# The fourteen middle pairs of a perceiver layer's batches: a loop over them, or a program written out

## The chip, the cores and the metric

One NeuronCore of one Trainium2 chip runs the whole kernel in one launch. The metric is device time in microseconds, from launch to end on that core; lower is better. The kernel is written in Bass: each of the five engines (TensorE, VectorE, ScalarE, GpSimd and SyncE, which issues transfers) has a program of its own, and semaphores order them among each other. In the profile's rows the engines are PE (its weight loads are PEld), DVE, ACT, POOL and SP.

## The reference

32 batches of 64 query rows of width 256 (x) attend over 1601 context rows of width 256, with 16 heads of 16; then they attend among themselves, and a mixture of experts follows. Each of the three is added to x. All is float32.

```
x = x + cross_attention(layernorm(x), ctx, ctx)     # Wq, Wk, Wv, Wo with biases; softmax over 1601 keys
x = x + self_attention(layernorm(x))                # causal, 64 keys
x = x + moe(layernorm(x))                           # 8 experts, top 2 of a softmax router, capacity 320 each,
                                                    # silu(x @ w_gate.T) shared, w_down per expert
```

An expert counts its tokens in the order of the batches, so the experts' part of a pair of batches needs a running count of all pairs before it.

## The kernel before

A *step* is one batch's cross attention; a *pair* is two steps (the first with c = 0, the second with c = 1), because two batches of 64 rows fill 128 partitions for what follows. What follows cross attention (its output projection, self attention, the experts) is the *tail* of a pair, and runs a pair later, woven into the steps of the next pair.

A step goes over 13 tiles of 128 context rows (the last has 65). SLOTS (line 82) lists by tile what TensorE does in order: S0 and S1 are the scores of the tile for eight heads each (lines 977 and 978), PV the product of exponentials and values of the tile before (line 994); K, A and V prepare the *next* batch meanwhile: keys of a group of four tiles (line 919), scores of those keys that only serve the row maxima (A, line 959; VectorE reduces them in line 697), and values (line 919). M, XT and Q turn maxima and prepare the queries of the batch after the next. T is a place for one piece of the tail (T_SLOT, line 115), and D0 to D2 are places where other engines take up parts that were put off (PUT_OFF, line 117). The maxima of the last group are taken over padded columns (66 a batch, cols_of, line 138), in both kernels.

GpSimd cuts each context group in two parts (lines 477 and 479: a rounded part and what is left), and makes the reciprocal roots of the norms (line 482). ScalarE takes exponentials (line 562) and copies keys out of PSUM (line 574); VectorE makes their remainders (line 687), the reductions and most of the tail; the first norm of the tail is applied by VectorE in line 764 (xn2), put off to the fourth tile of a first step. SyncE moves keys and queries to the layout that the scores want (line 363) and loads context (line 393).

The same function runs on every engine (`run`, line 277): two steps that only prepare, the two steps of pair 0, then a loop over pairs 1 to 14, then the two steps of the last pair, then the tail of the last pair alone. In the loop i is a register: semaphore values to wait for, and addresses of transfers in DRAM, are worked out from it by register instructions, on every engine. The steps ahead of the loop and behind it have a Python integer for b, and the same code then gives constants; `isinstance(b, int) and b == 0` tells the very first batch, which needs no wait for a batch before it.

Of the kernel before, what the change touches and what calls it, by code (L numbers as in the profile page):

```python
# [32 lines left out]
P = 128  # L33
# [109 lines left out]
def build(nc, a, out):  # L143
    with ExitStack() as ctx:
# [132 lines left out]
        def run(eng, step, tail_only, begin):  # L277

            begin()
            step(eng, -2, 0, None, main=False, prep=False, qprep=True, tail=False)  # L280
            step(eng, -1, 1, None, main=False, prep=True, qprep=True, tail=False)
            step(eng, 0, 0, 0, main=True, prep=True, qprep=True, tail=False)
            step(eng, 1, 1, 0, main=True, prep=True, qprep=True, tail=False)
            with eng.Fori(1, BP - 1) as i:
                step(eng, i * 2, 0, i, main=True, prep=True, qprep=True, tail=True)
                step(eng, i * 2 + 1, 1, i, main=True, prep=True, qprep=True, tail=True)
            step(eng, B - 2, 0, BP - 1, main=True, prep=True, qprep=False, tail=True)
            step(eng, B - 1, 1, BP - 1, main=True, prep=False, qprep=False, tail=True)
            tail_only(BP - 1)
# [20 lines left out]
        def _(sp):  # L310
# [20 lines left out]
            def step(sp, b, c, i, main, prep, qprep, tail):  # L331
                if qprep:
                    if main or prep:
                        sp.wait_ge(q_filled, b * 2 + 3)
                    sp.dma_start(xq[:], xr[bass.ds(b * TQ + 2 * TQ, TQ), :]).then_inc(xq_in, 16)
                if prep:
                    stack_q(sp, b + 1, 1 - c, main)
                    load_ctx(sp, b + 1, 3)
                    stack_k(sp, b + 1, 0, main)
                if main and isinstance(b, int) and b == 0:  # L340
                    late_weights(0)
                if qprep:
                    load_ctx(sp, b + 2, 0)
                if prep:
                    stack_k(sp, b + 1, 1, main)
                if main and isinstance(b, int) and b == 0:
                    late_weights(1)
                if qprep:
                    load_ctx(sp, b + 2, 1)
                if prep:  # L350
                    stack_k(sp, b + 1, 2, main)
                if main and isinstance(b, int) and b == 0:
                    late_weights(2)
                if qprep:
                    load_ctx(sp, b + 2, 2)
                if prep:
                    stack_k(sp, b + 1, 3, main)
                if main and isinstance(b, int) and b == 0:
                    late_weights(3)

            def move(sp, dst, src, done):
# [3 lines left out]
            def stack_q(sp, b, c, main):  # L365
                sp.wait_ge(q_cut_step, b * 4 + 4)
                apart(sp)
                if main and not (isinstance(b, int) and b == 1):
                    sp.wait_ge(scores_ready, b * TILES - TILES)
                for hf in range(2):  # L370
                    rows, own = slice(hf * HR, (hf + 1) * HR), slice(hf * HB * TQ, (hf + 1) * HB * TQ)
                    move(sp, q_pair[c][0:HR, :, hf], q_hi[rows, :, own], q_in)
                    move(sp, q_pair[c][HR:P, :, hf], q_hi[rows, :, own], q_in)
                    move(sp, q_max[c][0:HR, :, hf], q_lo[rows], q_in)
# [12 lines left out]
                    move(sp, k_one[0:HR, :, hf, cols], k_hi[gr % 2][rows, :, 0:n], k_in[gr])  # L387

            def load_ctx(sp, b, gr):
                if not (isinstance(b, int) and b == 0 and gr == 0):  # L390
                    sp.wait_ge(ctx_cut, b * GROUPS + gr)
                n = min(GROUP * P, S - gr * GROUP * P)
                sp.dma_start(ctx_raw[:, :, 0:n],
                             ctx_t[bass.ds(b * C, C), gr * GROUP * P:gr * GROUP * P + n]
                             .rearrange("(k p) s -> p k s", p=P)).then_inc(ctx_in, 16)

            def tail_only(p):
# [8 lines left out]
        def _(pool):  # L406
# [35 lines left out]
            def cut_q(b):  # L442

                v = b * 4
                pool.wait_ge(q_drained, b * 2 + 2)
                if not (isinstance(b, int) and b == 0):
                    pool.wait_ge(q_cut_step, v)
                    pool.wait_ge(q_in, b * MOVES)
                    pool.wait_ge(a_filled, b * A_USES)
                apart(pool)  # L450
                g.tensor_copy(qT_hi[:], qT[:]).then_inc(q_cut_step, 1)
                pool.wait_ge(q_cut_step, v + 1)
                spread(q_hi, qT_hi[:].bitcast(F32), head_mask).then_inc(q_cut_step, 1)
                g.tensor_tensor(qT_lo[:], qT[:], qT_hi[:].bitcast(F32), ALU.subtract).then_inc(q_cut_step, 1)
                pool.wait_ge(q_cut_step, v + 3)
                spread(q_lo, qT_lo[:], block_mask).then_inc(q_cut_step, 1)
# [8 lines left out]
            def cut_ctx(b, c, gr):  # L465

                n = cols_of(gr)
                pool.wait_ge(ctx_in, (b * GROUPS + gr + 1) * 16)

                if gr >= 2:  # L470
                    pool.wait_ge(v_filled, b * V_USES + 2 * gr - 2)
                elif not (isinstance(b, int) and b == 0):
                    pool.wait_ge(v_filled, b * V_USES - 1 + gr)
                src = ctx_raw[:, :, 0:n]
                hi, lo = ctx_hi[gr % 2][:, :, 0:n], ctx_lo[gr % 2][:, :, 0:n]
                apart(pool)
                g.tensor_copy(hi, src).then_inc(ctx_hi_made, 1)  # L477
                pool.wait_ge(ctx_hi_made, b * GROUPS + gr + 1)
                g.tensor_tensor(lo, src, hi.bitcast(F32), ALU.subtract).then_inc(ctx_cut, 1)  # L479
# [57 lines left out]
        def _(act):  # L537
# [10 lines left out]

            def load_res(act, p):

                act.dma_start(x_res[:], xr[bass.ds(p * P, P), :]).then_inc(res_in, 16)

            def store(act, p):
                tail_wait(act, "dve", "y7", p)
                act.dma_start(outr[bass.ds(p * P, P), :], y_sb[:]).then_inc(out_done, 16)

            def exp_tile(b, c, t):
                par, r = (c + t) % 2, rows_of(t)
                act.wait_ge(scores_ready, b * TILES + t + 1)
                if not (isinstance(b, int) and b == 0 and t < 2):  # L560
                    act.wait_ge(pv_done, b * TILES + t - 1)
                s.activation(probs[par][0:r, :], s_ps[par][0:r].rearrange("p a n -> p (a n)"),  # L562
                             ACT.Exp).then_inc(probs_ready, 1)

            def k_part(b, gr, m):

                n = cols_of(gr)
                if m == 0:
                    if gr >= 2:
                        act.wait_ge(k_in[gr - 2], b * MOVES + MOVES)  # L570
                    elif not (isinstance(b, int) and b == 0):
                        act.wait_ge(k_in[gr + 2], b * MOVES)
                act.wait_ge(k_filled, b * 8 + gr * 2 + m + 1)
                s.activation(k_hi[gr % 2][:, m, 0:n],  # L574
# [90 lines left out]
        def _(dve):  # L665
# [64 lines left out]

            def q_part(b):
                dve.wait_ge(q_filled, b * 2 + 2)
                if not (isinstance(b, int) and b == 0):
                    dve.wait_ge(q_cut_step, b * 4)
                for m in range(KC):
                    ins = v.tensor_scalar(qT[:, m, :], yz_ps[YZ[("Q",)]][:, m * TQ:(m + 1) * TQ],
# [115 lines left out]
            def step(dve, b, c, i, main, prep, qprep, tail):  # L852
# [19 lines left out]
                        for n in tail_of_slot(c, t):  # L872
                            tail_part(n, i - 1)
                if main:
                    if c == 0 and not (isinstance(i, int) and i == 0):
                        tail_wait(dve, "pe", "p_turned1", i - 1)
                    copy_o(b, c, i)

# [10 lines left out]
        def _(pe):  # L889
# [8 lines left out]
            def yz_free(it, b):  # L898

                n = YZ_ORDER.index(it)  # L900
                if isinstance(b, int) and b == -2:
                    return
                if n < 2:
                    pe.wait_ge(q_drained, b * 2 + n + 3)
# [58 lines left out]
            def scores(b, c, t, m):  # L963

                par, r = (c + t) % 2, rows_of(t)
                if m == 0:
                    if t == 0:
                        pe.wait_ge(q_in, b * MOVES + MOVES)
                        pe.wait_ge(max_rows_made, b * 2 + 2)
                    if t % GROUP == 0:  # L970
                        pe.wait_ge(k_in[t // GROUP], b * MOVES + MOVES)
                    if not (isinstance(b, int) and b == 0 and t < 2):
                        pe.wait_ge(probs_ready, b * TILES + t - 1)
                cols = slice(t * P, t * P + r)
                for hf in range(2):
# [6 lines left out]
            def pv(b, c, t):  # L982
# [2 lines left out]
                pe.wait_ge(probs_ready, b * TILES + t + 1)  # L985
                if t == 0:
                    pe.wait_ge(v_copied, b * V_USES + V_USES)
                    if not (isinstance(b, int) and b == 0):
                        pe.wait_ge(o_copied, b)
                for gr in range(4):  # L990
                    for j in range(4):
# [115 lines left out]
            def step(pe, b, c, i, main, prep, qprep, tail):  # L1107
                if main and c == 0:

                    last_x[0] = lambda: pe.wait_ge(v_copied, b * V_USES + V_USES)  # L1110
                    if isinstance(b, int) and b == 0:
                        pe.wait_ge(ones_set, 3)
                for t, it in pieces():
                    if it in (S0, S1) and main:
# [22 lines left out]
                            tail_part(n, i - 1)  # L1137
                if main:
                    pv(b, c, TILES - 1)
                if isinstance(b, int) and b == 1:  # L1140
                    pe.wait_ge(tail_weights_in, 16 * N_TAIL_WEIGHTS)

            def tail_only(p):
# [38 lines left out]
```

## Time and profile before

| what | value |
|---|---|
| time before, median of 3 runs | 2433.81 us (2431.44 to 2435.19) |
| the profiled execution | 2432.66 us, span 2430.9 us |
| TensorE matmuls busy | 2210.1 us, 91% of the span |
| VectorE, ScalarE, GpSimd busy | 45%, 34%, 24% |
| mean granted TensorE clock | 0.956 of full speed |
| transfers | 252.78 MB, of them 3.82 MB and 0.63 MB on two queues of instructions |

### The profile page before, as it was taken

To read this page: it belongs to the slowest core of one execution; us is meant where nothing else is said; L and a number is where in the kernel's file an instruction comes from. 1 tells how busy PE (TensorE), PEld (TensorE's weight loads), DVE (VectorE), ACT (ScalarE), POOL (GpSimd) and SP (SyncE) were. 2 spreads that over 40 slices of the span, in tenths; PEclk is the share of its full clock that TensorE was granted. 3 is DMA by queue.
4 is the path that set the end of the run, shared out by engine and by line. 5 is a ranking of instruction groups with operands and counts; after the bars stand their busy time and mean duration, and the time that the engine had idled before them with its cause. 6 is when DMAs were issued, how large, how long until landed. Compare 5 with 4: busy or idle time off the path is not lost.

```text
span 2430.9 us, 63979 instructions
## 1 busy us (share of the span) xinstructions
PE 2210.1 (91%) x25152; PEld 1760.8 (72%) x25152; DVE 1105.6 (45%) x2244; ACT 836.9 (34%) x1140; POOL 595.1 (24%) x562
## 2 busy tenths in 40 slices
PE   5999989899898998989999898998999989899985
PEld 4777867677776877867678676876868778677753
DVE  4434534455353454534445343553544545344522
ACT  3333423243332433423333242433424334243420
POOL 3222223222222321223222222221223222132100
PEclk9999999999999999999999999999999999999986
DMA  4765535435454444435435354444545445355300
GB/s 118 184 171 117 119 80 118 114 84 124 94 115 101 109 91 107 113 86 124 112 88 123 86 118 107 92 103 94 124 93 119 100 96 124 81 117 119 84 7 2
DMA packets 184406, 252.78 MB, mean 104 GB/s; under 512 B 52128, under 2 KB 85024, under 8 KB 183584
## 3 DMA queue, kind: packets, MB, share of 16 engines
q1 hardware_dynamic: 179488, 244.14, 43.9%
q8 instruction: 233, 3.82, 0.7%
q10 hardware_dynamic: 4608, 4.20, 0.5%
q14 instruction: 77, 0.63, 0.1%
HBM read 63.61 MB, written 2.10 MB: 27 GB/s over the span
## 4 chain that ended last, share of the span: by engine, by line
PE 74%; DVE 7%; issue 7%; DMA 4%; ACT 4%; SPq 3%; POOL 0%; DVEq 0%; ACTq 0%; POOLq 0%
PE x_ps L925 14%; PE x_ps L919 13%; PE yz_ps L919 11%; PE yz_ps L959 9%; PE o_ps L994 8%; PE s_ps L977 7%; PE s_ps L978 6%; DMA k_one<-k_hi 4%; SPq L363 3%; ACT k_hi L574 2%; DVE k_lo L687 2%; PE yz_ps L1005 2%; PE x_ps L1062 2%; DVE maxima L697 2%; PE x_ps L1075 1%
## 5 line engine op out<-in xcount | busy, mean ns | idle before, releaser
L697 DVE TENSOR_REDUCE maxima<-yz_ps 128x1 f32<-128x512 f32 x768 | 515.4, 688 | 343.6 <-PE yz_ps L959 316.3
L562 ACT ACTIVATE probs<-s_ps 128x1024 f32<-128x1024 f32 (+1 forms) x416 | 426.6, 1026 | 516.8 <-PE s_ps L978 513.9
L977 PE MATMUL s_ps<-q_pair,k_pair 128*128 128x256 f32 (+1 forms) x1664 | 480.5, 313 | 0.0
L978 PE MATMUL s_ps<-q_max,k_one 65*128 65x256 f32 (+1 forms) x1664 | 436.9, 287 | 0.0
L959 PE MATMUL yz_ps<-k_hi,q_hi 128*128 128x512 f32 (+1 forms) x1024 | 381.7, 409 | 44.2 <-DVE k_lo L687 36.5
L687 DVE SCALAR_TENSOR_TENSOR k_lo<-yz_ps,bk,k_hi 128x512 fp32r<-128x512 f32 (+1 forms) x256 | 162.3, 634 | 441.8 <-ACT k_hi L574 438.2
L977 PEld LDWEIGHTS s_ps<-q_pair,k_pair 128*128 128x128 f32 (+1 forms) x1664 | 317.7, 191 | 37.9 <-issue 29.7
L574 ACT ACTIVATE k_hi<-yz_ps,bk 128x512 fp32r<-128x512 f32 (+1 forms) x256 | 152.3, 595 | 550.5 <-PE yz_ps L919 439.2
L978 PEld LDWEIGHTS s_ps<-q_max,k_one 65*128 65x128 f32 (+1 forms) x1664 | 317.6, 191 | 27.8 <-issue 11.8
L919 PE MATMUL yz_ps<-ctx_hi,wk_hi 128*128 128x512 f32 (+1 forms) x512 | 209.0, 408 | 106.5 <-issue 86.7
L994 PE MATMUL o_ps<-probs,v_sb 128*32 128x64 f32 x13312 | 285.3, 223 | 0.7 <-ACT probs L562 0.7
L994 PEld LDWEIGHTS o_ps<-probs,v_sb 128*32 128x32 f32 x13312 | 215.6, 110 | 66.7 <-issue 38.1
L925 PE MATMUL x_ps<-w_down,k_block 128*128 128x512 f32 x512 | 239.0, 610 | 11.8 <-POOL k_block L506 8.3
L959 PEld LDWEIGHTS yz_ps<-k_hi,q_hi 128*128 128x128 f32 x1024 | 178.6, 191 | 95.5 <-DVE k_lo L687 43.2
L479 POOL TENSOR_TENSOR ctx_lo<-ctx_raw,ctx_hi 128x1024 fp32r<-128x1024 f32 (+1 forms) x128 | 244.4, 1909 | 10.3
L919 PE MATMUL x_ps<-wv_hi,ctx_hi 128*128 128x256 f32 (+1 forms) x832 | 241.4, 290 | 1.7
L919 PE MATMUL x_ps<-wv_lo,ctx_hi 128*128 128x256 f32 (+1 forms) x832 | 236.5, 284 | 0.0
L919 PE MATMUL x_ps<-wv_hi,ctx_lo 128*128 128x256 f32 (+1 forms) x832 | 235.9, 284 | 0.0
L477 POOL CAST ctx_hi<-ctx_raw 128x1024 fp32r<-128x1024 f32 (+1 forms) x128 | 109.4, 854 | 446.9 <-PE x_ps L919 435.1
L919 PEld LDWEIGHTS yz_ps<-ctx_hi,wk_hi 128*128 128x128 f32 x512 | 102.2, 200 | 149.1 <-issue 106.8
L590 ACT ACTIVATE v_sb<-x_ps 128x512 f32<-128x512 f32 (+1 forms) x224 | 127.3, 568 | 201.4 <-PE x_ps L919 199.2
L919 PE MATMUL yz_ps<-ctx_lo,wk_hi 128*128 128x512 f32 (+1 forms) x512 | 195.8, 382 | 0.0
(135 smaller groups left out, 2489.8 us busy)
## 6 DMA issues: line engine op xcount, KB each, us to landing
ctx_raw<-in_ctx_t SPq DMA_DIRECT2D x96, 512.0 KB, 3.7
k_pair<-k_hi SPq DMA_DIRECT2D x192, 256.0 KB, 5.2
k_pair<-k_lo SPq DMA_DIRECT2D x192, 256.0 KB, 5.0
k_one<-k_hi SPq DMA_DIRECT2D x192, 256.0 KB, 5.1
q_pair<-q_hi SPq DMA_DIRECT2D x128, 128.0 KB
q_max<-q_lo SPq DMA_DIRECT2D x64, 128.0 KB
w_down<-in_down SPq DMA_DIRECT2D x4, 1024.0 KB, 7.9
ctx_raw<-in_ctx_t SPq DMA_DIRECT2D x32, 65.0 KB, 2.0
```

Of the source, the lines that this page charges most:

```text
L479: g.tensor_tensor(lo, src, hi.bitcast(F32), ALU.subtract).then_inc(ctx_cut, 1)
L562: s.activation(probs[par][0:r, :], s_ps[par][0:r].rearrange("p a n -> p (a n)"), ACT.Exp).then_inc(probs_ready, 1)
L574: s.activation(k_hi[gr % 2][:, m, 0:n], yz_ps[YZ[("K", gr, m)]][:, 0:n], ACT.Identity, bias=bk[:, m:m + 1]).then_inc(k_hi_made, 1)
L590: s.activation(dst[:, :, 0:D], src, ACT.Copy).then_inc(v_copied, 1)
L687: v.scalar_tensor_tensor(out=k_lo[gr % 2][:, m, 0:n], in0=yz_ps[YZ[("K", gr, m)]][:, 0:n], scalar=bk[:, m:m + 1], in1=k_hi[gr % 2][:, m, 0 ...
L697: v.tensor_reduce(maxima[:, gr, j:j + 1], ps[:, 0:GROUP * P], AX.X, ALU.max).then_inc(a_reduced, 1)
L919: ins = mm(out_, w_[:, k], m_[:, k], start=(n == 0), stop=(n == 3 * KC - 1))
L925: ins = mm(out_, w_(k), m_(k), start=(k == 0), stop=(k == chunks - 1))
L959: ins = mm(ps[:, k * n:(k + 1) * n], q_hi[:, m, (q % 4) * P:(q % 4 + 1) * P], k_hi[gr % 2][:, m, 0:n], start=True, stop=True)
L977: mm(o, k_pair[:, m, hf, cols], q_pair[c][:, m, hf], start=True, stop=False)
L978: ins = mm(o, k_one[:, m, hf, cols], q_max[c][:, m, hf], start=False, stop=True)
L994: ins = mm(o_ps[32 * j:32 * j + 32, gr * TQ:(gr + 1) * TQ], v_sb[c][0:r, off:off + 32], probs[par][0:r, h * TQ:(h + 1) * TQ], start=(t == ...
```

## The change

The loop over pairs 1 to 14 becomes a Python loop: the two steps are written out fourteen times in every engine's program. i and b are then integers everywhere, so that waits have constants, transfers have fixed addresses, and the tests for a register (`isinstance`) go. The first batch's special cases stay as they are. The diff, with repeated edits of one kind shown once:

```diff
             step(eng, 0, 0, 0, main=True, prep=True, qprep=True, tail=False)
             step(eng, 1, 1, 0, main=True, prep=True, qprep=True, tail=False)
-            with eng.Fori(1, BP - 1) as i:
+            for i in range(1, BP - 1):
                 step(eng, i * 2, 0, i, main=True, prep=True, qprep=True, tail=True)
                 step(eng, i * 2 + 1, 1, i, main=True, prep=True, qprep=True, tail=True)
...
-                    sp.dma_start(xq[:], xr[bass.ds(b * TQ + 2 * TQ, TQ), :]).then_inc(xq_in, 16)
+                    sp.dma_start(xq[:], xr[(b + 2) * TQ:(b + 3) * TQ, :]).then_inc(xq_in, 16)
...
-                if main and isinstance(b, int) and b == 0:
+                if main and b == 0:
                     late_weights(0)
...
-                if main and not (isinstance(b, int) and b == 1):
+                if main and b != 1:
                     sp.wait_ge(scores_ready, b * TILES - TILES)
...
-                if not (isinstance(b, int) and b == 0 and gr == 0):
+                if not (b == 0 and gr == 0):
                     sp.wait_ge(ctx_cut, b * GROUPS + gr)
                 n = min(GROUP * P, S - gr * GROUP * P)
                 sp.dma_start(ctx_raw[:, :, 0:n],
-                             ctx_t[bass.ds(b * C, C), gr * GROUP * P:gr * GROUP * P + n]
+                             ctx_t[b * C:(b + 1) * C, gr * GROUP * P:gr * GROUP * P + n]
...
-                if not (isinstance(b, int) and b == 0):
+                if b:
                     pool.wait_ge(q_cut_step, v)
...
-                act.dma_start(x_res[:], xr[bass.ds(p * P, P), :]).then_inc(res_in, 16)
+                act.dma_start(x_res[:], xr[p * P:(p + 1) * P, :]).then_inc(res_in, 16)
...
-                act.dma_start(outr[bass.ds(p * P, P), :], y_sb[:]).then_inc(out_done, 16)
+                act.dma_start(outr[p * P:(p + 1) * P, :], y_sb[:]).then_inc(out_done, 16)
```

## Rows read from the trace of the kernel before

**Rows 1.** The page's first line.

```profile
span 2430.9 us, 63979 instructions
```

**Rows 2.** TensorE's waits: line, releaser, us in total, times, longest.

```profile
PE yz_ps L919 <- issue: 86.7, 13, 7.4
```

**Rows 3.** Timeline of TensorE at a turn: start, us, what, [idle before <- releaser].

```profile
770.83 0.65 PE L994 MATMUL o_ps<-probs,v_sb 65*32 65x64 f32 x32
777.96 0.79 PE L919 MATMUL yz_ps<-ctx_hi,wk_hi 128*128 128x512 f32 x1 [6.48 <-issue]
```

**Rows 4.** Timeline of TensorE where the loop is left.

```profile
2239.47 0.50 PE L919 MATMUL yz_ps<-ctx_hi,wk_hi 128*128 128x512 f32 x1
```

**Rows 5.** Windows: stretch, us, busy us by engine (instructions), PEclk, DMA share, GB/s.

```profile
773.30:783.30 10.00, 5.34 (x17) 4.57 (x18) 0.75 (x1) 1.28 (x2) 2.23 (x3) 0.50 0.59 137
2115.50:2239.10 123.60, 119.86 (x1415) 94.94 (x1417) 61.27 (x127) 45.24 (x62) 33.38 (x30) 1.00 0.48 108
2239.10:2249.30 10.20, 10.08 (x120) 8.59 (x109) 5.03 (x11) 4.65 (x7) 3.66 (x4) 1.00 0.78 190
```

**Rows 6.** Timeline of weight loads: first load of a tile's scores, six places.

```profile
344.94 0.19 PEld L977 LDWEIGHTS s_ps<-q_pair,k_pair 128*128 128x128 f32 x1
...
767.74 0.14 PEld L977 LDWEIGHTS s_ps<-q_pair,k_pair 128*65 128x65 f32 x1 [0.24 <-issue]
...
784.60 0.19 PEld L977 LDWEIGHTS s_ps<-q_pair,k_pair 128*128 128x128 f32 x1
...
2105.53 0.19 PEld L977 LDWEIGHTS s_ps<-q_pair,k_pair 128*128 128x128 f32 x1
...
2235.79 0.14 PEld L977 LDWEIGHTS s_ps<-q_pair,k_pair 128*65 128x65 f32 x1 [0.24 <-issue]
...
2243.66 0.19 PEld L977 LDWEIGHTS s_ps<-q_pair,k_pair 128*128 128x128 f32 x1
```

**Rows 7.** Timeline after the exit: ScalarE's key copy, and the first product over these keys.

```profile
2241.23 0.69 ACT L574 ACTIVATE k_hi<-yz_ps,bk 128x512 fp32r<-128x512 f32 x1 [2.84 <-DMA k_one<-k_hi]
...
2244.25 0.39 PE L959 MATMUL yz_ps<-k_hi,q_hi 128*128 128x512 f32 x1
```

**Rows 8.** Waits of the transfer queue.

```profile
SPq L363 <- PE s_ps L978: 615.7, 68, 16.2
```

**Rows 9.** Weight loads: tiles 3, 5, 8 (from 0) of two first steps, second after exit.

```profile
2116.47 0.19 PEld L977 LDWEIGHTS s_ps<-q_pair,k_pair 128*128 128x128 f32 x1
...
2126.36 0.19 PEld L977 LDWEIGHTS s_ps<-q_pair,k_pair 128*128 128x128 f32 x1
...
2144.41 0.19 PEld L977 LDWEIGHTS s_ps<-q_pair,k_pair 128*128 128x128 f32 x1 [0.39 <-issue]
...
2254.61 0.19 PEld L977 LDWEIGHTS s_ps<-q_pair,k_pair 128*128 128x128 f32 x1
...
2265.07 0.19 PEld L977 LDWEIGHTS s_ps<-q_pair,k_pair 128*128 128x128 f32 x1
...
2283.11 0.19 PEld L977 LDWEIGHTS s_ps<-q_pair,k_pair 128*128 128x128 f32 x1 [0.38 <-issue]
```

**Rows 10.** Line 764 (duration ns min/median/max), and timelines beside line 479.

```profile
L764 DVE TENSOR_SCALAR xn<-x,t_mv x16: 404/406/2581, 211.5 to 2357.6; 128x256 f32<-128x256 f32 x16
...
2118.29 0.41 DVE L764 TENSOR_SCALAR xn<-x,t_mv 128x256 f32<-128x256 f32 x1
...
2118.41 2.54 POOL L479 TENSOR_TENSOR ctx_lo<-ctx_raw,ctx_hi 128x1024 fp32r<-128x1024 f32 x1
...
2256.49 2.58 DVE L764 TENSOR_SCALAR xn<-x,t_mv 128x256 f32<-128x256 f32 x1
...
2256.53 2.38 POOL L479 TENSOR_TENSOR ctx_lo<-ctx_raw,ctx_hi 128x1024 fp32r<-128x1024 f32 x1
```

**Rows 11.** The page's larger instruction queue; waits ahead of line 994's loads.

```profile
q8 instruction: 233, 3.82, 0.7%
...
PEld o_ps L994 <- issue: 38.1, 172, 0.3
```

More of the change, by code:

```diff
@@ L345, in step @@
                     stack_k(sp, b + 1, 1, main)
-                if main and isinstance(b, int) and b == 0:
+                if main and b == 0:
                     late_weights(1)
@@ L351, in step @@
                     stack_k(sp, b + 1, 2, main)
-                if main and isinstance(b, int) and b == 0:
+                if main and b == 0:
                     late_weights(2)
@@ L357, in step @@
                     stack_k(sp, b + 1, 3, main)
-                if main and isinstance(b, int) and b == 0:
+                if main and b == 0:
                     late_weights(3)
@@ L471, in cut_ctx @@
                     pool.wait_ge(v_filled, b * V_USES + 2 * gr - 2)
-                elif not (isinstance(b, int) and b == 0):
+                elif b:
                     pool.wait_ge(v_filled, b * V_USES - 1 + gr)
@@ L559, in exp_tile @@
                 act.wait_ge(scores_ready, b * TILES + t + 1)
-                if not (isinstance(b, int) and b == 0 and t < 2):
+                if not (b == 0 and t < 2):
                     act.wait_ge(pv_done, b * TILES + t - 1)
@@ L570, in k_part @@
                         act.wait_ge(k_in[gr - 2], b * MOVES + MOVES)
-                    elif not (isinstance(b, int) and b == 0):
+                    elif b:
                         act.wait_ge(k_in[gr + 2], b * MOVES)
@@ L732, in q_part @@
                 dve.wait_ge(q_filled, b * 2 + 2)
-                if not (isinstance(b, int) and b == 0):
+                if b:
                     dve.wait_ge(q_cut_step, b * 4)
@@ L874, in step @@
                 if main:
-                    if c == 0 and not (isinstance(i, int) and i == 0):
+                    if c == 0 and i:
                         tail_wait(dve, "pe", "p_turned1", i - 1)
@@ L900, in yz_free @@
                 n = YZ_ORDER.index(it)
-                if isinstance(b, int) and b == -2:
+                if b == -2:
                     return
@@ L971, in scores @@
                         pe.wait_ge(k_in[t // GROUP], b * MOVES + MOVES)
-                    if not (isinstance(b, int) and b == 0 and t < 2):
+                    if not (b == 0 and t < 2):
                         pe.wait_ge(probs_ready, b * TILES + t - 1)
@@ L987, in pv @@
                     pe.wait_ge(v_copied, b * V_USES + V_USES)
-                    if not (isinstance(b, int) and b == 0):
+                    if b:
                         pe.wait_ge(o_copied, b)
@@ L1110, in step @@
                     last_x[0] = lambda: pe.wait_ge(v_copied, b * V_USES + V_USES)
-                    if isinstance(b, int) and b == 0:
+                    if b == 0:
                         pe.wait_ge(ones_set, 3)
@@ L1139, in step @@
                     pv(b, c, TILES - 1)
-                if isinstance(b, int) and b == 1:
+                if b == 1:
                     pe.wait_ge(tail_weights_in, 16 * N_TAIL_WEIGHTS)
```

## The prediction

> **What bounds the kernel now.** The first view is the page: the span is 2430.9 us [rows 1], TensorE is busy in 91% of it and no other engine in half, so what TensorE loses is what the time can give back. The second view is TensorE's waits, longest first: its largest single idle is 86.7 us in 13 pieces, ahead of the projection of line 919, released by "issue", that is by nothing the profile shows [rows 2]. Thirteen is the number of times a loop of fourteen turns goes back to its top. The timeline around one of these places shows it: the last PV product of a pair starts at 770.83 and lasts 0.65, the next matmul (the first key projection of the next pair's first step) starts at 777.96 after 6.48 us of idle [rows 3]. No data is late there. The place where the loop is left says so: after the same last PV product the same projection starts at 2239.47 with no idle at all [rows 4].
>
> The third view is the granted clock by stretch. From 773.3 to 783.3 it is 0.50 (the lower level, 1.2 GHz), so the matmuls after the gap run slow for some 5 us; over 2115.5 to 2239.1, and over the ten microseconds after the loop's exit, it is 1.00 (2.4 GHz) [rows 5]. The clock fell after TensorE had stood still, so a gap costs more than its idle.
>
> **The change part by part.** All engines' fourteen turns become one straight program. Engines, order, tiles, transfers and buffers stay; what goes is the branch at the turn and the register arithmetic that makes wait values and addresses.
>
> *The thirteen turns.* The price of one is read in two ways, both from the starts of weight loads of the score line 977 [rows 6]. (a) By place: from the thirteenth tile of a second step to the second tile of the next first step it is 784.60 - 767.74 = 16.86 us over a turn, and 2243.66 - 2235.79 = 7.87 us over the exit: 8.99 us, 6.48 idle and 2.51 of slow clock. The mean idle is 86.7 / 13 = 6.67, so one costs 6.67 + 2.51 = 9.18, and thirteen 119.3 us. (b) By period: twelve pairs take 2105.53 - 344.94 = 1760.59, 146.72 each; the last turn, which ends in the exit, takes 2243.66 - 2105.53 = 138.13. That is 8.59 a pair, 111.6 us for thirteen. (b) also holds whatever else in that one pair was late. I take the middle, -115.5 us, and keep both ends.
>
> What is late next where the gap goes? At the exit all of it can be read. ScalarE's copy of the first keys waits for the transfer of the pair's earlier keys and begins at 2241.23 after 2.84 us, and the first product that needs these keys' pass starts at 2244.25, with no idle before it [rows 7]. So that wait stays hidden, by some 2 us. The transfer queue itself is not full: it stands 615.7 us waiting for TensorE's scores alone [rows 8], and pairs shorter by 6% still leave it that. I cost both at nothing; the exit's figure holds what they took.
>
> *The register arithmetic.* The last pair's first step (after the exit) is already straight code, with the same instructions as a loop step in its first nine tiles. Counted from 0, from tile 5 to tile 8 the loop's step takes 2144.41 - 2126.36 = 18.05 us and the straight one 2283.11 - 2265.07 = 18.04 [rows 9]. The arithmetic is hidden under TensorE's matmuls: 0. Slots that this step lacks (it prepares no further queries) and second steps can't be compared; the stretch compared is the nearest row, so I leave 0 and let the low end reach a few us further.
>
> *A new delay that the straight code brings.* From tile 3 to tile 5 the same two steps differ: 2126.36 - 2116.47 = 9.89 in the loop and 2265.07 - 2254.61 = 10.46 straight, 0.57 us more [rows 9]. The reason stands beside it [rows 10]. VectorE's normalisation of line 764 takes 0.41 us in the loop and 2.58 in the straight step; the median over its 16 is 0.406 and the longest 2.581. GpSimd's subtraction of line 479 starts 0.12 us after it in the loop, and 0.04 to 0.05 us after it in the straight step, and there VectorE ends only when GpSimd does. The pair of instructions is the same, only the lead differs, by some 0.08 us, and constants in place of registers are what changed. The fourteen loop pairs will run that straight code, so I count it in each: 14 x 0.57 = +8.0 us. Its ends are 0 (the lead stays as it is in the loop) and 14 x 2.17 = 30.4 (TensorE pays all of the longer instruction; the row shows a quarter of it).
>
> The Trainium skill has a rule that would decide this otherwise ("SBUF — State Buffer", section "SBUF: two separate sides"): VectorE in a two-port mode and GpSimd share one pair of ports as an exclusive lock, and whichever starts first has it for its whole instruction. By that VectorE, which starts first in both steps, would never wait, and the sum would be without the 8.0. The trace agrees that one blocks the other wholly, and differs on who: with a recorded lead of under 0.05 us the one that started first lost.
>
> **Sum.** The profiled execution took 2432.66 us, 1.8 more than its span and 1.15 less than the median of 2433.81. 2432.66 - 115.5 + 8.0 = 2325.2; on the median's level 2326 us, 4.4% less.
>
> **The rivals.**
> *The collision does not come.* The lead in an unrolled step could be the loop's 0.12 us again, since it hangs on some 0.08 us. For it: all loop pairs kept clear of it. Against it: the one straight step in the trace hit it, with the same code. Time 2433.81 - 115.5 = 2318.
>
> *More collisions.* Slots and second steps that no straight step with a tail covers may shift likewise. VectorE's other normalisations are of the same kind, and GpSimd has eight such subtractions a pair. With the upper price, or three more like the measured one in each pair, it is 2318 + 24 to 32, 2342 to 2350. Against: none showed in the loop or in the straight steps ahead of it.
>
> *Another wait takes the gap's place.* With the gap gone the transfers of a pair's last keys start late against TensorE; ScalarE's 2.84 us wait [rows 7] would then come out on TensorE at each turn, with up to as much again of slow clock: 13 x 5.7 = 74 back, 2400. Against: the exit had this wait and no idle.
>
> *Slower: straight code is fetched late.* The place is TensorE's instruction stream: the larger of two instruction queues moves 233 packets over the span [rows 11]; the price of one late is that of a turn, 9.2 us. Of 107.5 us gained 12 late ones would eat everything, and 23, one in ten, give 2326 + 212 = 2538. For it: the program grows about fourteen times in length. Against: the instructions executed are as many as before, 3.82 MB already moved for them, so each turn was fetched anew; and inside a turn, straight for 140 us, the waits for "issue" ahead of line 994's loads are 0.3 us at the longest [rows 11].
>
> *No change.* The gap would be something that the branch does not cause. "Advanced Engine Details and Errata" of the Trainium skill (section "Control Flow Timing") gives a compare-and-branch some 108 ns; by it, thirteen branches are worth an estimated 1.4 us. The row shows 6.48 us of idle where the branch is taken and none where it is not [rows 3, 4], so that price is not what a taken branch costs here. If the idle had another cause that straight code keeps, the time would be 2433.81 with at most a collision's 8 us added, 2434 to 2442.
>
> **How the numbers follow.** Forecast 0.54; no collision 0.25; more collisions 0.12; another wait in the gap's place 0.04; late fetches 0.03; no change 0.02. The range takes the first three: from 2433.81 - 119.3 - 4 (arithmetic that turns out to be on the path) = 2310 to 2345, which leaves out the worst collisions and the last three cases. What a measurement of this kernel can tell from no change is 0.2%, about 5 us. Faster 0.95, within it 0.02, slower 0.03 (the late fetches).
>
> **What would show it.** Right: no idle of several us ahead of line 919 in TensorE's waits; the granted clock 1.00 from the first turn of the middle pairs to the end of them; pairs of 138 to 139 us between the starts of the same score load, all alike. The collision: line 764's median duration near 2.6 us rather than 0.41, with its tile 3 to tile 5 at 10.46. Wrong: "issue" pieces of 5 to 7 us at places without a branch (late fetch), a pair that is not shorter than 143 us (another wait), or second steps that lost more than the first steps gained.

## The result, and the profile after

The straight program takes 2316.86 us (median of 4, 2315.16 to 2319.7) where the loop takes 2432.62 (median of 4, 2428.38 to 2435.19): ratio 0.953, with a 95% interval of 0.951 to 0.954. The forecast of 2326 was 9 us too high, 0.4%, and the range held the time.

The profiled execution's span is 115.8 us shorter than that of [rows 1]. The page of the kernel after, its first line, the busy times, the granted clock over the span in 40 slices, and the instruction queues (packets, MB, share):

```profile
span 2315.1 us, 57892 instructions
...
PE 2168.1 (94%) x25152; PEld 1730.6 (75%) x25152; DVE 1135.2 (49%) x2244; ACT 836.5 (36%) x1140; POOL 591.8 (26%) x562
...
PEclk9999999999999999999999999999999999999986
...
q8 instruction: 200, 3.28, 0.6%
q14 instruction: 52, 0.43, 0.1%
```

6087 instructions fewer are executed. The mean granted clock is 0.986 where it was 0.956; the clock row, in tenths of a slice, is too coarse to show it and reads the same on both pages. And *less* instruction data is fetched than before, not more (the larger queue of [rows 11] had 233 packets and 3.82 MB).

The longest waits of TensorE's matmuls (line, releaser, us in total, times, longest). The piece of [rows 2] is gone from them:

```profile
PE yz_ps L959 <- DVE k_lo L687: 37.0, 58, 3.4
PE x_ps L1037 <- DVE xn L764: 19.1, 18, 2.8
PE yz_ps L1013 <- DVE xq L723: 14.0, 1, 14.0
```

TensorE's timeline at the place that answers to [rows 3], the start of the same pair. The projection follows the last PV product with no idle, as it did at the loop's exit [rows 4]:

```profile
745.55 0.65 PE L994 MATMUL o_ps<-probs,v_sb 65*32 65x64 f32 x32
746.13 0.50 PE L919 MATMUL yz_ps<-ctx_hi,wk_hi 128*128 128x512 f32 x1
```

Two windows of the kernel after (columns as in [rows 5]): the ten microseconds of that place, and twelve pairs. The granted clock is 1.00 in both:

```profile
746.00:756.00 10.00, 9.88 (x104) 8.39 (x93) 4.90 (x10) 4.65 (x7) 3.66 (x4) 1.00 0.74 185
...
338.03:1991.75 1653.72, 1604.86 (x18867) 1287.36 (x18866) 849.71 (x1680) 617.90 (x853) 441.84 (x409) 1.00 0.49 111
```

The weight loads that answer to [rows 6]: tile 1 of the first step of pair 2 and of pair 14 (twelve pairs apart, the second and the last row), and the two loads around the former turn. Next to them are tile 1 of pair 1 (the very first row), tiles 8 and 10 of a second step and tiles 3 and 5 of a first step, used further on:

```profile
194.32 0.19 PEld L977 LDWEIGHTS s_ps<-q_pair,k_pair 128*128 128x128 f32 x1
...
338.03 0.19 PEld L977 LDWEIGHTS s_ps<-q_pair,k_pair 128*128 128x128 f32 x1
...
713.99 0.19 PEld L977 LDWEIGHTS s_ps<-q_pair,k_pair 128*128 128x128 f32 x1
...
728.31 0.19 PEld L977 LDWEIGHTS s_ps<-q_pair,k_pair 128*128 128x128 f32 x1 [0.24 <-issue]
...
742.46 0.14 PEld L977 LDWEIGHTS s_ps<-q_pair,k_pair 128*65 128x65 f32 x1 [0.24 <-issue]
...
750.33 0.19 PEld L977 LDWEIGHTS s_ps<-q_pair,k_pair 128*128 128x128 f32 x1
...
1036.40 0.19 PEld L977 LDWEIGHTS s_ps<-q_pair,k_pair 128*128 128x128 f32 x1
...
1046.83 0.19 PEld L977 LDWEIGHTS s_ps<-q_pair,k_pair 128*128 128x128 f32 x1
...
1991.75 0.19 PEld L977 LDWEIGHTS s_ps<-q_pair,k_pair 128*128 128x128 f32 x1
```

Over the former turn 750.33 - 742.46 = 7.87 us pass, to the hundredth what the exit took and 8.99 less than a turn. A pair now takes 1653.72 / 12 = 137.81 us, against 146.72. Pair 1 stands apart with 338.03 - 194.32 = 143.71 us. It was nearly as much longer than the others in the kernel before (151.75 us), and TensorE waits 5.9 us in it for VectorE's key remainders of line 687, where the next pair waits 1.0.

The collision came too. Line 764 (durations in ns, minimum/median/maximum), then one instance on VectorE and its neighbour on GpSimd:

```profile
L764 DVE TENSOR_SCALAR xn<-x,t_mv x16: 412/2556/2573, 212.5 to 2241.8; 128x256 f32<-128x256 f32 x16
...
1037.62 0.75 DVE L687 SCALAR_TENSOR_TENSOR k_lo<-yz_ps,bk,k_hi 128x512 fp32r<-128x512 f32 x1 [0.28 <-ACT k_hi L574]
1038.28 2.56 DVE L764 TENSOR_SCALAR xn<-x,t_mv 128x256 f32<-128x256 f32 x1
...
1038.31 2.38 POOL L479 TENSOR_TENSOR ctx_lo<-ctx_raw,ctx_hi 128x1024 fp32r<-128x1024 f32 x1
```

VectorE's long instruction is the median now and no longer the exception of [rows 10]. From tile 3 to tile 5 of a first step it takes 1046.83 - 1036.40 = 10.43 us, where the loop took 9.89 [rows 9].

### The profile page after: what moved, and what is told of

It is laid out like the page before. It is cut to its first block, busy times and chain, and to the rows that moved or that the text cites. A ratio compares the mean times of both kernels' runs of the same rounds, so it can differ in the third digit from the quotient of the medians.

```text
span 2315.1 us, 57892 instructions
## 1 busy us (share of the span) xinstructions
PE 2168.1 (94%) x25152; PEld 1730.6 (75%) x25152; DVE 1135.2 (49%) x2244; ACT 836.5 (36%) x1140; POOL 591.8 (26%) x562
## 4 chain that ended last, share of the span: by engine, by line
PE 75%; DVE 9%; DMA 5%; ACT 5%; SPq 4%; issue 2%; POOL 0%; DVEq 0%; POOLq 0%; ACTq 0%
PE x_ps L925 15%; PE x_ps L919 13%; PE yz_ps L919 10%; PE yz_ps L959 9%; PE o_ps L994 8%; PE s_ps L977 7%; PE s_ps L978 6%; DMA k_one<-k_hi 5%; SPq L363 4%; DVE k_lo L687 3%; ACT k_hi L574 2%; PE yz_ps L1005 2%; DVE xn L764 2%; PE x_ps L1062 2%; DVE maxima L697 1%
## 5 line engine op out<-in xcount | busy, mean ns | idle before, releaser
L977 PE MATMUL s_ps<-q_pair,k_pair 128*128 128x256 f32 (+1 forms) x1664 | 471.1, 308 | 0.0
L978 PE MATMUL s_ps<-q_max,k_one 65*128 65x256 f32 (+1 forms) x1664 | 428.0, 283 | 0.0
L959 PE MATMUL yz_ps<-k_hi,q_hi 128*128 128x512 f32 (+1 forms) x1024 | 377.0, 404 | 44.1 <-DVE k_lo L687 37.0
L977 PEld LDWEIGHTS s_ps<-q_pair,k_pair 128*128 128x128 f32 (+1 forms) x1664 | 309.6, 186 | 37.2 <-issue 29.5
L978 PEld LDWEIGHTS s_ps<-q_max,k_one 65*128 65x128 f32 (+1 forms) x1664 | 309.7, 186 | 26.9 <-issue 11.8
L919 PE MATMUL yz_ps<-ctx_hi,wk_hi 128*128 128x512 f32 (+1 forms) x512 | 199.6, 390 | 20.0 <-DVE maxima L697 13.1
L919 PE MATMUL yz_ps<-ctx_lo,wk_hi 128*128 128x512 f32 (+1 forms) x512 | 187.7, 367 | 0.0
L919 PE MATMUL yz_ps<-ctx_hi,wk_lo 128*128 128x512 f32 (+1 forms) x512 | 187.4, 366 | 0.0
```

What stands on the lines that cost most here:

```text
L919: ins = mm(out_, w_[:, k], m_[:, k], start=(n == 0), stop=(n == 3 * KC - 1))
L959: ins = mm(ps[:, k * n:(k + 1) * n], q_hi[:, m, (q % 4) * P:(q % 4 + 1) * P], k_hi[gr % 2][:, m, 0:n], start=True, stop=True)
L977: mm(o, k_pair[:, m, hf, cols], q_pair[c][:, m, hf], start=True, stop=False)
L978: ins = mm(o, k_one[:, m, hf, cols], q_max[c][:, m, hf], start=False, stop=True)
```

## The experiments

Each kernel ran beside the kernel before, whose medians were 2431.66 (e1 to e4), 2429.8 (e5 to e8) and 2431.14 (e9 to e12). Theory A is the one of the prediction: a far taken branch and the slow clock behind it cost the time, and the collision comes with the straight code. For the collision there was a proposed cause: ScalarE's first key copy of a group (line 574) has two waits, one for the keys and one for transfers. In the loop the copy itself carries the wait for the keys and starts 0.04 us after the recorded end of the projection; in the straight program a semaphore instruction ahead of it carries that wait, and the copy starts after 0.10 us.

**e1_swap: the order of two waits.** The kernel after, with ScalarE's two waits exchanged:

```
     n = cols_of(gr)
+    act.wait_ge(k_filled, b * 8 + gr * 2 + m + 1)
     if m == 0:
         if gr >= 2:
             act.wait_ge(k_in[gr - 2], b * MOVES + MOVES)
         elif b:
             act.wait_ge(k_in[gr + 2], b * MOVES)
-    act.wait_ge(k_filled, b * 8 + gr * 2 + m + 1)
     s.activation(k_hi[...], ...)
```

> The straight program, but ScalarE's two waits ahead of a group's first key copy (for the keys of that group to be finished by TensorE, and for the transfers that last read the buffer) are asked for in the other order. Theory A (the order of these two waits sets VectorE's lead over GpSimd, and with it the collision): line 764 back to a median near 0.41 us, tile 3 to tile 5 of first steps back from 10.43 to 9.89 us, about 7 us less than the straight program's 2316.9: 2309 to 2311. Rival B (the lead comes from the register arithmetic that is gone elsewhere): line 764 stays at 2.56 us, 2317.

Measured: 2315.34 (2308.16 to 2318.66), ratio 0.951 (0.950 to 0.953). The profile of e1_swap: line 764, the same place as above on ScalarE, VectorE and GpSimd, tiles 3 and 5 there, and tile 1 of pairs 2 and 14:

```profile
L764 DVE TENSOR_SCALAR xn<-x,t_mv x16: 405/405/412, 216.5 to 2240.5; 128x256 f32<-128x256 f32 x16
...
1038.36 0.69 ACT L574 ACTIVATE k_hi<-yz_ps,bk 128x512 fp32r<-128x512 f32 x1 [2.91 <-PE yz_ps L919]
...
1039.08 0.75 DVE L687 SCALAR_TENSOR_TENSOR k_lo<-yz_ps,bk,k_hi 128x512 fp32r<-128x512 f32 x1 [0.22 <-ACT k_hi L574]
1039.74 0.41 DVE L764 TENSOR_SCALAR xn<-x,t_mv 128x256 f32<-128x256 f32 x1
...
1039.83 2.58 POOL L479 TENSOR_TENSOR ctx_lo<-ctx_raw,ctx_hi 128x1024 fp32r<-128x1024 f32 x1
...
1037.93 0.19 PEld L977 LDWEIGHTS s_ps<-q_pair,k_pair 128*128 128x128 f32 x1
...
1047.81 0.19 PEld L977 LDWEIGHTS s_ps<-q_pair,k_pair 128*128 128x128 f32 x1
...
341.69 0.19 PEld L977 LDWEIGHTS s_ps<-q_pair,k_pair 128*128 128x128 f32 x1
...
1988.80 0.19 PEld L977 LDWEIGHTS s_ps<-q_pair,k_pair 128*128 128x128 f32 x1
```

ScalarE's copy starts 0.04 us after the projection again, VectorE waits 0.06 us less for it (0.22 for 0.28), VectorE's lead over GpSimd is 0.09 us in place of 0.03, and the collision is gone from all 15 instances that had it. Tile 3 to tile 5 takes 9.88, and a pair (1988.80 - 341.69) / 12 = 137.26 us, 0.55 less than in the kernel after. Fourteen times that is 7.7 us, but the medians differ by 1.5, and the expected 2309 to 2311 did not come. The stretch before the twelve pairs varies as much: tile 1 of pair 2 comes at 341.69 in e1, at 338.03 in the kernel after, and at 335.39 in the same program built again (e12). So the mechanism is shown by the profile, and its worth by the periods only; the times do not tell the two kernels apart.

**e4_loop_swap: the same exchange in the loop.** The kernel before, with e1's edit.

> The loop as before, but with ScalarE's two waits ahead of a group's first key copy asked for in the other order. Theory A: the collision comes into the loop, line 764 near 2.56 us in fourteen pairs, 14 x 0.5 = 7 us more than before: 2440. Rival B: 0.41 us as before, 2432.

Measured: 2429.15 (2423.85 to 2434.66), ratio 0.999 (0.998 to 1.000); of the 14 loop pairs one collided, at a lead of 0.08 us. The expectation of 2440 missed: in the loop the order of the waits does not bring the collision. In either order the copy there carries the wait for the keys itself and starts 0.04 us after the projection.

**e2_hint: the same loop with a branch hint.** Every engine's loop gets a prefetch hint for its back edge, at the top of a turn:

```
-            with eng.Fori(1, BP - 1) as i:
+            with eng.bass.Fori(1, BP - 1, engines=bass.OrderedEngineSet([eng.engine]), hint_back_edge=True) as i:
```

> The loop as before, registers and all, with a prefetch hint for the back-edge's target at the top of each turn on every engine. Theory A (a turn costs the fetch of the loop's head, and the clock that falls meanwhile): the 6.7 us of idle ahead of line 919 go or shrink to well under 1 us, the clock stays 1.00, 2432.6 - 117 = 2315 to 2320. Rival C (a taken branch itself, or the register work around it, costs the time): 2432 as before.

Measured: 2417.09 (2406.18 to 2424.02), ratio 0.994 (0.992 to 0.996). TensorE's wait in e2_hint:

```profile
PE yz_ps L919 <- issue: 77.7, 13, 7.1
```

Neither number came: 13 gaps remain, 5.98 us each instead of 6.67.

**e9_hint12 and e10_hint10: the hint placed late.** TensorE alone gets the hint, at the last tile of the second step, or at the third from the end. For that the loop is written by hand on every engine, with a register, a label and a branch back (cut here but for the branch):

```
+    if c == 1 and t == 12 and it == S0 and not isinstance(b, int):      # e10: t == 10
+        hints.append(pe.mark_branch_hint_location())
...
+                if hints:
+                    nc_.engines[e].br_lt(regs, BP - 1, ...).branch_hint(hints[0])
```

> The loop as before, with the prefetch hint for TensorE's back-edge alone, given at the start of the last tile of a pair, 3.4 us ahead of the branch, where the second experiment gave it 140 us ahead. Theory F (a turn waits for the loop's head to arrive, which takes some 6.7 us there; a hint fetches it early, and one given a whole turn ahead is mostly lost again): idle 6.7 - 3.4 = 3.3 us a turn or less, and less slow clock: 2430 - 13 x 3.4 = 2386 at the most, 2313 at the least. Rival G (where the hint stands doesn't matter): 2417 as in the second experiment.

> The same with the hint at the start of the third tile from the end, 17.6 us ahead of the branch. Theory F: more time than the fetch needs, so no idle at the turns and the clock at 1.00, 2315, if the block is still there after 17 us of straight code; if it is not, some 2417 as in the second experiment. Rival G: 2417.

Measured: 2413.37, ratio 0.993 (0.990 to 0.996), and 2411.01, ratio 0.991 (0.989 to 0.993). TensorE's wait in e10_hint10:

```profile
PE yz_ps L932 <- issue: 77.5, 13, 7.1
```

No effect of the hint's place can be seen. The theory that a hint given at the top comes too early fell.

What the gap waits for can be read in the packets of the larger instruction queue (q8, 16 KB each). Its row in two windows: 771.6 to 776.3 of the kernel before, inside the gap of [rows 3], and 619.3 to 626.1 of e10_hint10, one of its gaps:

```profile
q8 instruction: 2, 0.03, 5.4%
...
q8 instruction: 1, 0.02, 1.0%
```

In all 13 gaps of the kernel before two such packets start, and the next matmul starts 1.68 to 1.95 us after the end of the second, whether the gap is 5.5 or 7.4 us long. In all 39 gaps of e2, e9 and e10 it is one packet, and then 1.65 to 1.98 us. So the idle ends with a fetch of instructions, and the hint spared one packet of two: the queue moved 221 in each of these kernels, 233 before. Why the packet that is left starts only 1.2 to 4.3 us into the gap, and what the last 1.7 us are, stays open.

**e3_single: fourteen loops of one turn.** Meant to keep the registers and drop the taken branch:

```
-            with eng.Fori(1, BP - 1) as i:
+            for p in range(1, BP - 1):
+                with eng.Fori(p, p + 1) as i:
```

> Fourteen loops of one turn each written one after another: all register arithmetic stays, no branch back is taken. Theory A: as without turns and without the collision (waits are asked for as in the loop): 2432.6 - 117 = 2315, line 764 at 0.41 us. Rival D (the gain came from register arithmetic that is gone): 2425 or more.

Measured: 2316.71 (2314.47 to 2320.18), ratio 0.953 (0.952 to 0.954). But the profiled run has 58102 instructions, 210 more than the straight program and 5877 fewer than the loop: by that count i had become a constant in each. So it is inconclusive on registers, and shows only that a branch not taken costs nothing that can be seen. The expected 0.41 us of the normalisation (line 765 here) did not come either: 15 of 16 collided, and ScalarE's copy starts 0.10 us after the projection, as in the straight program.

```profile
L765 DVE TENSOR_SCALAR xn<-x,t_mv x16: 413/2569/2607, 215.0 to 2245.0; 128x256 f32<-128x256 f32 x16
```

**e5_regs: registers without a branch.** The loop's body written fourteen times, with i in a register that is counted up:

```
+            regs = eng.bass.alloc_registers("pair_i", engines=on)
+            eng.bass.regs_mov(regs, 1)
-            with eng.Fori(1, BP - 1) as i:
+            for _ in range(1, BP - 1):
+                i = eng.bass.snap(regs, min_val=1, max_val=BP - 2)
                 step(eng, i * 2, 0, i, ...)
                 step(eng, i * 2 + 1, 1, i, ...)
+                eng.bass.regs_alu(regs, regs, 1, op=ALU.add)
```

> The middle pairs written out one after another, with no branch at all, but with the pair's number still in a register: every wait value and address is worked out by register instructions as in the loop. Theory A (the turns cost 9.0 us each, the arithmetic nothing): 2432 - 13 x 9.03 = 2315, with line 764 at 0.41 us, since the waits are asked for as in the loop. Rival D (the arithmetic that the change took away is what it gained): 2425 or more.

Measured: 2313.76 (2311.29 to 2322.54), ratio 0.953 (0.951 to 0.955). The profile of e5_regs: first line; the normalisation xn2 (line 769 here); and weight loads at tile 1 of pair 2, tiles 8 and 10 of a second step, and tile 1 of pair 14:

```profile
span 2311.1 us, 63839 instructions
...
L769 DVE TENSOR_SCALAR xn<-x,t_mv x16: 404/406/2569, 211.1 to 2237.8; 128x256 f32<-128x256 f32 x16
...
336.13 0.19 PEld L982 LDWEIGHTS s_ps<-q_pair,k_pair 128*128 128x128 f32 x1
...
711.47 0.19 PEld L982 LDWEIGHTS s_ps<-q_pair,k_pair 128*128 128x128 f32 x1
...
726.03 0.19 PEld L982 LDWEIGHTS s_ps<-q_pair,k_pair 128*128 128x128 f32 x1 [0.24 <-issue]
...
1988.46 0.19 PEld L982 LDWEIGHTS s_ps<-q_pair,k_pair 128*128 128x128 f32 x1
```

All the loop's instructions but 140, ten for each of the fourteen pairs, are there, and all the gain is too: the branch back is the cost, and not the registers. Against the kernel before the period is 146.72 - (1988.46 - 336.13) / 12 = 146.72 - 137.69 = 9.03 us shorter: this is a turn. Against e1_swap it is 0.43 longer; neither has the collision in those pairs, so this is the register arithmetic (with the order of ScalarE's two waits, which also differs). It can be seen by place: tile 8 to tile 10 of a second step takes 14.56 us here and 14.32 in the kernel after. In the kernel before it takes 753.59 - 739.02 = 14.57:

```profile
739.02 0.19 PEld L977 LDWEIGHTS s_ps<-q_pair,k_pair 128*128 128x128 f32 x1
...
753.59 0.19 PEld L977 LDWEIGHTS s_ps<-q_pair,k_pair 128*128 128x128 f32 x1 [0.24 <-issue]
```

**e6_seven: half the turns.** Seven turns of two pairs each:

```
-            with eng.Fori(1, BP - 1) as i:
+            with eng.Fori(0, (BP - 2) // 2) as j:
+                for i in (j * 2 + 1, j * 2 + 2):
...
```

> The loop goes seven times over two pairs: six turns instead of thirteen, arithmetic as before. Theory A: seven turns less at 9.03 us, 2432 - 63 = 2369. Rival D (arithmetic, and not the turns): 2432.

Measured: 2365.22 (2361.36 to 2372.47), ratio 0.974 (0.972 to 0.976), as expected. Six branches back remain where there were thirteen, so (2429.8 - 2365.22) / 7 = 9.2 us each. TensorE's wait in e6_seven:

```profile
PE yz_ps L920 <- issue: 40.2, 6, 7.4
```

**e7_near, e11_spin18 and e8_spin: a standstill without a far branch.** The straight program, with an empty loop in TensorE's program alone ahead of each middle pair, of 2, 18 and 40 turns:

```
             for i in range(1, BP - 1):
+                if spin:                # TensorE only: 2 in e7, 18 in e11, 40 in e8
+                    with eng.Fori(0, spin):
+                        pass
```

> The straight program, and on TensorE alone, ahead of each of the fourteen middle pairs, an empty loop of two turns: fourteen taken branches to a place a few instructions back. Theory A (what a turn pays for is fetching a far target): some 0.2 us a place, 2317 + 3 = 2320, no idle above 1 us ahead of line 919. Rival C (a taken branch costs the time wherever it goes): 2317 + 14 x 9 = 2444.

> The straight program with an empty loop of eighteen turns on TensorE ahead of each middle pair, which at 0.36 us a turn (measured with forty) gives about the idle of a turn of the loop before, 6.5 us, without a far fetch. Theory A (idle, and the slow clock after it, are the whole price of a turn): 14 x (6.5 + 2.4) = 125 over the straight program: 2442, clock 0.50 for some 7 to 10 us at each place. Rival E (the fetch or the branch adds something of its own): 2317 + 14 x 6.5 = 2408 or less.

> The same with an empty loop of forty turns, so that TensorE stands still without a fetch. With idle X at each place (read from the profile; 4 to 7 us if a near turn takes 0.1 to 0.17 us): theory A (the clock falls because TensorE stood still, whatever the reason) 2317 + 14 x (X + 2.4), for X = 6 us 2435, granted clock 0.50 for some 10 us at each place. Rival E (the slow clock belongs to the branch back or the fetch): 2317 + 14 x X, clock 1.00 throughout, 2401 for X = 6.

Measured: e7 2323.77 (2322.28 to 2325.74), ratio 0.957 (0.955 to 0.958); e11 2432.08 (2430.51 to 2437.13), ratio 1.001 (1.000 to 1.002); e8 2540.81 (2539.45 to 2543.4), ratio 1.046 (1.044 to 1.047). In e7_near the projection has one row of waits that the straight program lacks:

```profile
PE yz_ps L922 <- DVE qT L739: 4.4, 13, 0.5
```

With one more piece of 0.3 that is (4.4 + 0.3) / 14 = 0.34 us a place; by the medians it is (2323.77 - 2316.8) / 14 = 0.5, and the time is 4 us over the expected 2320. A branch to an instruction just executed is cheap, and the far one is what costs. A projection in the kernel after, then e11_spin18: TensorE's waits ahead of the projection, its first slow matmuls, and tile 1 of pairs 2 and 14:

```profile
746.47 0.40 PE L919 MATMUL yz_ps<-ctx_lo,wk_hi 128*128 128x512 f32 x1
...
PE yz_ps L922 <- issue: 88.4, 14, 6.5
...
780.86 0.76 PE L922 MATMUL yz_ps<-ctx_hi,wk_hi 128*128 128x512 f32 x1 [6.34 <-issue]
781.42 0.63 PE L922 MATMUL yz_ps<-ctx_lo,wk_hi 128*128 128x512 f32 x1
...
349.02 0.19 PEld L980 LDWEIGHTS s_ps<-q_pair,k_pair 128*128 128x128 f32 x1
...
2105.69 0.19 PEld L980 LDWEIGHTS s_ps<-q_pair,k_pair 128*128 128x128 f32 x1
```

and in e8_spin the waits and the same two tiles:

```profile
PE yz_ps L922 <- issue: 202.1, 14, 14.7
...
367.18 0.19 PEld L980 LDWEIGHTS s_ps<-q_pair,k_pair 128*128 128x128 f32 x1
...
2214.05 0.19 PEld L980 LDWEIGHTS s_ps<-q_pair,k_pair 128*128 128x128 f32 x1
```

e11 is the loop's gap made by other means: 6.31 us of idle at each place, and in its gaps one packet of the larger instruction queue or none, where a turn of the loop has two. By period it costs (2105.69 - 349.02) / 12 - 137.81 = 8.58 us a place, so 2.27 come on top of the idle (by the medians it is 8.24, and 1.9 on top): the first projections after it take 0.63 us where they took 0.40 in the straight program. A rival on record had no slow clock behind such a gap and at most 2408; it is out. Theory A's 2442 was 10 us too high. e8's idle is 14.44, its cost by period (2214.05 - 367.18) / 12 - 137.81 = 16.10, 1.66 on top, less than theory A's 2.4. So the surcharge follows the gap as such and does not grow with it.

**e12_straight: the kernel after again,** built anew beside the last three.

> The straight program unchanged, built anew, as a measure of what two builds of one program differ by on the same chip: 2317, within 4 us.

Measured: 2316.79 (2313.28 to 2320.29), ratio 0.953 (0.952 to 0.955). The collision is the same in it, so it is a property of the program and not of one execution:

```profile
L764 DVE TENSOR_SCALAR xn<-x,t_mv x16: 413/2570/2582, 209.7 to 2239.3; 128x256 f32<-128x256 f32 x16
```

The four best kernels (e5_regs 2313.8, e1_swap 2315.3, e3_single 2316.7, the kernel after 2316.9) lie within some 3 us with overlapping ranges; none is shown to beat the kernel after.

## Why the prediction was right, by its steps

- **Thirteen turns, -115.5.** Right in kind and nearly in size: 9.03 by period (e5_regs) is -117.4, inside the two ends given. e5, e6 and e7 show that the far taken branch is the cause. Of 9.03, 6.67 are idle [rows 2], and the other 2.36 fall behind it, where the clock is 0.50 [rows 5]; e11, with 2.27 behind an idle of 6.31, shows that they follow the standstill and not the branch. The Trainium skill says something on the cause ("Runtime: NRT & Kernel Launch", section "Instruction fetch mechanics"): a taken branch whose target is outside the small window of instructions at hand must first have it fetched by DMA. Far and near branch (6.67 and 0.34 us of idle) agree with it, and so do the two packets of instructions in each gap, with the next matmul always 1.68 to 1.95 us behind the second. How the rest of the idle divides no run shows.
- **What is late next: nothing.** Right. ScalarE's wait for the keys' transfer [rows 7] stays hidden at each former turn (no idle there, 7.87 us by place), and the thirteen pairs from pair 2 on take 136.9 to 138.8 us each, a little under the 138 to 139 that were named as the sign. Pair 1, with 143.71, is over the line of 143 that was to show another wait; it was 5.0 us above the others in the kernel before and is 5.9 above them now, so the change did not bring its wait.
- **Register arithmetic, 0.** Off by 0.43 us a pair, 6 us in all. The stretch compared (tiles 5 to 8 of a first step) is a place where it is indeed hidden; the cost stands where the text said it could not look: 0.25 of it between tiles 8 and 10 of second steps (14.57 in the loop, 14.32 in the kernel after). The low end had been moved for it.
- **The collision, +8.0.** Right: 0.55 a pair, 7.7 us, a quarter of VectorE's 2.15 longer instruction. "Constants in place of registers are what changed" was too coarse: with registers in straight code (e5) it stays away, but so it does with constants and the two waits exchanged (e1). What decides is when ScalarE's key copy starts: 0.04 us after the projection where it carries the wait for the keys itself (the loop, e1, e4, the loop pairs of e5), 0.10 where it does not (the kernel after, e3).
- **The sum.** -117.4 - 6.0 + 7.7 = -115.7, and the spans differ by 115.8. That agreement is in part luck: up to tile 1 of pair 2 the difference is 344.94 - 338.03 = 6.91 us, where one turn with its two small terms is worth 8.91, and behind pair 14, where no turn is left, it is 2.0. The 9 us by which the forecast was too high are these 6 and 2 of the turns, and the level of the medians.
- **The rivals.** "The collision does not come" was out by its mechanism, yet its 2318 is nearer to the measured time than the forecast: the two small errors of the sum nearly cancel the collision. Late fetching did not come: the instruction queues moved less, and from pair 2 on to pair 14 no idle of TensorE's matmuls is put to "issue", and none of its weight loads' idles put to it is over 0.63 us. More collisions, a new wait and no change did not come either.

## What to carry to other kernels

In a loop whose turn is 140 us long, look ahead of the loop's first matmul for an idle with no releaser, and compare it with the place where the loop is left: the difference, slow matmuls included, is what straight code gives back (a body written twice gives about half of it, as e6 shows). Read the first straight copy of a loop's step in the trace before, if there is one, tile by tile: it showed the collision and its price before the change was made. Count the packets of the instruction queue inside an idle with no releaser: here they told a fetch from a mere standstill. A period over many pairs separates effects of half a microsecond a pair that the total time cannot.

## What was not expected of the hardware

- A prefetch hint for the branch took 0.7 to 0.8 us off an idle of 6.67, wherever it stood (e2, e9, e10), and one of the two packets of instructions out of each gap.
- The collision between VectorE and GpSimd is decided by under 0.1 us. Over all fourteen profiles, VectorE's normalisation takes 0.41 us in the 110 instances with a recorded lead of 0.085 us or more, and 2.55 to 2.61 us in the 99 with 0.02 to 0.081, always ending 0.15 us after GpSimd. The rule weighed in the prediction (who starts first goes first) does not hold on recorded starts at leads this small.
- A gap of 14.4 us costs no more slow clock behind it (1.66 us) than one of 6.3 (2.27).
